# The first queries behind the first keys, and the routing weights turned between the down products

## What was changed

The query weights are loaded by SyncE behind the first tail, where ScalarE issued them before. TensorE makes the first half of the first keys, turns the first tokens, makes the second half of the keys and then the queries; the idle matmuls between these are gone. One VectorE instruction less cleans the normalised tokens. At the end, the first SiLU of hidden jobs goes ahead of the last copies of job 4, and the products of hidden jobs, their turns and their copies have a new order. Where 64 small matmuls spread the weights over partitions, VectorE now writes each weight 32 times over, two jobs at a time, and TensorE turns the result by one transpose for each job. Three of the four pairs of weights, and the hidden values of jobs 4 and 7, are turned between down products.

```diff
--- before.py
+++ after.py
@@ -55,10 +55,11 @@
...
 JOB_BANKS = ((7, 7), (7, 7), (7, 4), (4, 5), (4, 5), (0, 1), (2, 3), (0, 1))
-TURN_BANKS = (6, 4, 5, 4, 5, 6, 2, 0)
-TURN_ORDER = (0, 1, 2, 5, 3, 4, 6, 7)
-HIDDEN_ORDER = {0: 1, 1: 1, 2: 1, 5: 2, 6: 3, 3: 4, 4: 4, 7: 5}
-WT_BANKS = (6, 7, 1, 3)
+TURN_BANKS = (6, 4, 5, 4, 2, 6, 3, 0)
+TURN_ORDER = (0, 1, 2, 5, 3, 6, 4, 7)
+HIDDEN_ORDER = {0: 1, 1: 1, 2: 2, 5: 3, 3: 4, 6: 5, 7: 6, 4: 7}
+WEIGHED_ORDER = (1, 2, 3, 3, 4, 4, 5, 5)
+WT_BANKS = (6, 4, 6, 1)
 DOWN_BANK = 5
@@ -162,7 +163,9 @@
...
         ctx_head = room_h[:, 0:HEADS * KH * HEAD].rearrange("p (b k t) -> p b k t", b=HEADS, k=KH)
-        k_sb = sb("k_sb", [128, 2, KH, CW])
+        room_k = sb("room_k", [128, max(2 * KH * CW, JOBS * 128)])
+        k_sb = room_k[:, 0:2 * KH * CW].rearrange("p (b j t) -> p b j t", b=2, j=KH)
+        w_rep = room_k[:, 0:JOBS * 128].rearrange("p (g e f) -> p g e f", g=JOBS, e=GE)
         room_v = sb("room_v", [128, max(2 * CH * NH * VW, JOBS * SUB * 128)])
@@ -201,7 +204,6 @@
...
         wsum = sb("wsum", [S, 1])
-        w_halves = sb("w_halves", [128, E // 2])
 
@@ -279,6 +281,7 @@
...
             sp.dma_start(ctx_tail[:, 0, 1, 0:TAIL], ctx_in[0, :, 1, HEAD:T]).then_inc(s.tail_in[0], 16)
+            sp.dma_start(wqT[:], wq_in).then_inc(wq_in_, 16)
             sp.wait_ge(x_own_in, 16)
@@ -377,7 +380,6 @@
...
             act.dma_start(early[:], early_in).then_inc(early_done, 16)
-            act.dma_start(wqT[:], wq_in).then_inc(wq_in_, 16)
             act.wait_ge(ident_ready, 1)
@@ -526,6 +528,9 @@
...
                             early_saved(2 + c, 1)
+                        if c == 1:
+                            nc.scalar.activation(warm[:], ident[0:1, 0:1], ACT.Silu)
+                            silu_early(slice(0, FIRST))
 
@@ -544,21 +549,18 @@
...
 
-                silu_early(slice(0, FIRST))
                 nc.scalar.activation(sh_gu[:, 0], sh_gu[:, 0], ACT.Silu).then_inc(s.silu_ready, 1)
...
                 nc.scalar.activation(warm[:], ident[0:1, 0:1], ACT.Exp)
-                for j in range(FIRST - 1):
+                tokens_turned(NT - 1)
+                for j in range(FIRST):
                     hidden_turned(j)
-                tokens_turned(NT - 1)
-                hidden_turned(2)
-                hidden_turned(5)
                 exp_logits(NT - 1)
...
                 silu_late(7)
-                for j in (3, 4, 6, 7):
+                for j in TURN_ORDER[FIRST:]:
                     hidden_turned(j)
@@ -613,8 +615,7 @@
...
                     dst, src = xh[:, i0:i1], xn[:, i0:i1]
-                    step(nc.vector.tensor_scalar(dst, src, 0.0, None, ALU.min))
-                    nc.vector.scalar_tensor_tensor(out=dst, in0=src, scalar=0.0, in1=dst, op0=ALU.max, op1=ALU.add
+                    nc.vector.scalar_tensor_tensor(out=dst, in0=src, scalar=0.0, in1=src, op0=ALU.min, op1=ALU.max
                                                    ).then_inc(xh_ready, 1)
@@ -734,7 +735,6 @@
...
                     nc.vector.memset(cand[:, E:], TOP_SENTINEL)
-                    nc.vector.memset(w_halves[:], 0.0)
                     step(nc.vector.memset(ones[:], 1.0))
@@ -820,32 +820,54 @@
...
                 dve.wait_ge(s.silu_ready, 1)
-                hidden_early(slice(0, FIRST))
+                hidden_early(slice(0, 2))
+                dve.wait_ge(s.silu_ready, 2)
+                hidden_shared()
                 token_raw(last)
...
                 token_moments(last)
+                hidden_early(slice(2, 3))
                 token_first(last)
                 hidden_late(5)
+                dve.wait_ge(s.silu_ready, 3)
+                hidden_early(slice(3, 4))
+                for stage in range(3):
+                    route(last, stage)
                 hidden_late(6)
-                dve.wait_ge(s.silu_ready, 3)
-                hidden_early(slice(FIRST, EARLY))
-                hidden_shared()
-                route(last, 0)
-                route(last, 1)
+                dve.wait_ge(s.pos_psum, 1)
+
+                def repeat_weights(i):
+                    for half in range(2):
+                        experts = slice(half * E // 2 + 2 * GE * i, half * E // 2 + 2 * GE * (i + 1))
+
+                        def repeated(a):
+                            return a.unsqueeze(2).to_broadcast([S, 2 * GE, FS])
+
+                        nc.vector.scalar_tensor_tensor(
+                            out=w_rep[half * OWN:half * OWN + S, 2 * i:2 * i + 2].rearrange("p g e f -> p (g e) f"),
+                            in0=repeated(PS[0:S, M_BANK, experts]), scalar=CAP - 0.5, in1=repeated(wtok[:, experts]),
+                            op0=ALU.is_lt, op1=ALU.mult).then_inc(s.weights_ready, 1)
+
+                repeat_weights(0)
                 hidden_late(7)
-                route(last, 2)
-                dve.wait_ge(s.pos_psum, 1)
-                for half in range(2):
-                    experts = slice(half * E // 2, (half + 1) * E // 2)
-                    nc.vector.scalar_tensor_tensor(out=w_halves[half * OWN:half * OWN + S], in0=PS[0:S, M_BANK, experts], scalar=CAP - 0.5,
-                                                   in1=wtok[:, experts], op0=ALU.is_lt, op1=ALU.mult).then_inc(s.weights_ready, 1)
-                for i in range(JOBS // 2):
+
+                def weigh_hidden(jobs):
+                    i, at = jobs.start // 2, jobs.start % 2 * 128
                     dve.wait_ge(s.wT_psum, i + 1)
-                    dve.wait_ge(s.hT_saved, max(TURN_ORDER.index(2 * i), TURN_ORDER.index(2 * i + 1)) + 1)
-                    nc.vector.tensor_tensor(
-                        hT[:, 2 * i:2 * i + 2], hT[:, 2 * i:2 * i + 2],
-                        PS[:, WT_BANKS[i], 0:256].rearrange("p (g t) -> p g t", g=2).unsqueeze(2).to_broadcast([128, 2, SUB, 128]),
-                        ALU.mult).then_inc(s.hw_ready, 1)
+                    dve.wait_ge(s.hT_saved, max(TURN_ORDER.index(j) for j in range(jobs.start, jobs.stop)) + 1)
+                    size = jobs.stop - jobs.start
+                    factors = PS[:, WT_BANKS[i], at:at + size * 128].rearrange("p (g t) -> p g t", g=size)
+                    nc.vector.tensor_tensor(hT[:, jobs], hT[:, jobs], factors.unsqueeze(2).to_broadcast([128, size, SUB, 128]),
+                                            ALU.mult).then_inc(s.hw_ready, 1)
+
+                weigh_hidden(slice(0, 1))
+                weigh_hidden(slice(1, 2))
+                repeat_weights(1)
+                hidden_early(slice(4, 5))
+                for i in range(1, JOBS // 2):
+                    weigh_hidden(slice(2 * i, 2 * i + 2))
+                    if i + 1 < JOBS // 2:
+                        repeat_weights(i + 1)
                 dve.wait_ge(s.y_psum, 1)
@@ -989,12 +1011,25 @@
...
                     stay_awake(10, S_BANK)
+
+                    def first_keys(k):
+                        for j in range(KH):
+                            ins = mm(PS[:, K_BANK[j], 0:TAIL], wk_raw[:, k, j * 128:(j + 1) * 128], ctx_tail[:, 0, k, 0:TAIL],
+                                     start=(k == 0), stop=(k == KH - 1))
+                            if k == KH - 1:
+                                ins.then_inc(s.k_psum, 1)
+
+                    pe.wait_ge(wk_half_in, 16)
+                    pe.wait_ge(tail_half_in, 16)
+                    first_keys(0)
                     pe.wait_ge(xh_ready, 1)
...
                     ins.then_inc(xT_psum, 1)
-                    stay_awake(2, S_BANK)
+                    pe.wait_ge(wk_in_, 16)
+                    pe.wait_ge(s.tail_in[0], 16)
+                    first_keys(1)
                     bank_next(q_saved, 1)
@@ -1002,20 +1037,7 @@
...
                     ins.then_inc(q_psum, 1)
-                    stay_awake(4, S_BANK)
-                if not general:
-                    pe.wait_ge(wk_half_in, 16)
-                    pe.wait_ge(tail_half_in, 16)
-                    for k in range(KH):
-                        if k == 1:
-                            pe.wait_ge(wk_in_, 16)
-                            pe.wait_ge(s.tail_in[0], 16)
-                        for j in range(KH):
-                            ins = mm(PS[:, K_BANK[j], 0:TAIL], wk_raw[:, k, j * 128:(j + 1) * 128], ctx_tail[:, 0, k, 0:TAIL],
-                                     start=(k == 0), stop=(k == KH - 1))
-                            if k == KH - 1:
-                                ins.then_inc(s.k_psum, 1)
-                else:
+                if general:
                     project_keys(0, 0)
@@ -1140,18 +1162,13 @@
...
                 turn_tokens(last)
-                turn_hidden(2)
-                pe.wait_ge(s.hT_saved, 1)
-                turn_hidden(5)
                 pe.wait_ge(s.xnT_ready, NT)
                 logits(last)
+                turn_hidden(2)
+                pe.wait_ge(s.h_ready, HIDDEN_ORDER[5])
                 gate_up(7, 0)
                 gate_up(7, 1)
```

(45 more changed lines are left out.)

## What the kernel has to compute

```python
def block(x, ctx, mask):                      # x 8x56x256, ctx 8x1500x256
    q = proj(layernorm(x), Wq, bq)            # 16 heads of 16
    k, v = proj(ctx, Wk, bk), proj(ctx, Wv, bv)
    p = softmax(where(mask, clip(q @ k.T / 4, -50, 50), -50))
    x = x + layernorm(scale * ((p @ v) @ Wo.T + bo)) * gamma + beta
    t = layernorm(x).reshape(-1, 256)
    w, ids = grouped_topk(sigmoid(t @ gate_w), bias)     # 64 experts, 6 of 4 groups
    valid = position_of_token_in_expert(ids) < CAP       # CAP = 48
    y = sum_over_experts(w * valid * ((silu(t @ w_gate[e]) * (t @ w_up[e])) @ w_down[e]))
    return x + y + (silu(t @ ws_gate) * (t @ ws_up)) @ ws_down
```

## Where the time went without the edit

| what | value |
|---|---|
| median of three executions | 147.93 us (147.68 to 148.08) |
| the profiled execution | 147.7 us, its span 145.1 us |
| TensorE, VectorE, ScalarE busy | 133.7, 87.7, 79.2 us |
| query weights: issued by ScalarE, to landing | 1.18 us, 5.1 us |
| two halves of the first tail: issued by SyncE, median to landing | 1.65 and 2.60 us, 6.2 us |
| first key product starts | 9.18 us |
| first scores start | 12.96 us |
| last routing pick starts (0.20 us) | 126.89 us |
| down products | 130.13 to 140.71 us |
| granted TensorE clock from 0 to 142 us | 1.00 in every stretch read |

### Its profile

The page is one execution under the profiler, slowest core; times in us unless marked ns, Lnnn a source line. Parts: engine busy times, 40 slices in busy tenths (PEclk is TensorE's granted clock), DMA queues, the critical chain, the costliest instruction groups (busy, mean ns, idle before and its releaser), DMA issues.

```text
span 145.1 us, 4218 instructions; the slowest of 8 cores (144.6 to 145.1 us)
## 1 busy us (share of the span) xinstructions
PE 133.7 (92%) x1748; PEld 88.4 (61%) x1748; DVE 87.7 (60%) x294; ACT 79.2 (55%) x133; POOL 10.7 (7%) x24
## 2 busy tenths in 40 slices
PE   5999998998999989999999999999989897989980
PEld 5985666765767756756666556575544345566640
DVE  1564882899364981689872068677248879855010
ACT  4005959359776679667567648665534848610010
POOL 7204000000000210000310000011000011000000
PEclk9999999999999999999999999999999999999998
DMA  4799999999999999999999100059999999700000
GB/s 107 202 298 318 299 349 304 334 317 328 329 322 309 347 312 327 322 307 314 294 318 304 61 5 2 5 125 325 268 269 324 350 319 315 311 15 7 0 5 27
DMA packets 7455, 34.07 MB, mean 235 GB/s; under 512 B 878, under 2 KB 3350, under 8 KB 5766
## 3 DMA queue, kind: packets, MB, share of 16 engines
q1 hardware_dynamic: 7142, 33.45, 73.2%
q10 hardware_dynamic: 288, 0.28, 0.8%
HBM read 33.67 MB, written 0.06 MB: 233 GB/s over the span
## 4 chain that ended last, share of the span: by engine, by line
PE 76%; DVE 11%; ACT 6%; issue 3%; POOL 1%; POOLq 0%; ACTq 0%; DVEq 0%
PE PS L975 14%; PE PS L894 12%; PE PS L883 10%; PE PS L911 9%; PE PS L1184 7%; PE PS L929 6%; PE PS L987 4%; PE PS L938 2%; PE PS L1014 2%; PE PS L1034 2%; ACT p_sb L417 2%; PE PS L982 1%; PE PS L960 1%; PE PS L1173 1%; DVE rden L657 1%
## 5 line engine op out<-in xcount | busy, mean ns | idle before, releaser
L417 ACT ACTIVATE p_sb<-PS,sc_bias,sc_scale 125x896 f32<-125x896 f32 (+1 forms) x24 | 26.3, 1096 | 17.9 <-PE PS L911 17.9
L642 DVE TENSOR_SCALAR p_sb<-p_sb 125x896 f32<-125x896 f32 (+1 forms) x24 | 15.0, 624 | 24.5 <-ACT p_sb L417 24.4
L894 PE MATMUL PS<-wv_raw,ctx_tail 128*125 128x256 f32 (+1 forms) x96 | 25.2, 396 | 0.0
L975 PE MATMUL PS<-w_slots,ownT 128*64 128x384 f32 x112 | 20.5, 496 | 0.8 <-ACT room_q L455 0.5
L883 PE MATMUL PS<-ctx_tail,wk_raw 128*128 128x376 f32 x56 | 20.6, 491 | 0.0
L894 PEld LDWEIGHTS PS<-wv_raw,ctx_tail 128*125 128x125 f32 (+1 forms) x96 | 16.7, 187 | 4.0 <-ACT k_sb L398 0.6
L911 PE MATMUL PS<-q_bd,k_sb 32*125 32x112 f32 (+1 forms) x384 | 16.9, 290 | 1.3 <-ACT k_sb L398 1.1
L929 PEld LDWEIGHTS PS<-p_sb,room_v 125*32 125x32 f32 (+1 forms) x768 | 10.9, 109 | 9.9 <-issue 8.1
L392 ACT ACTIVATE room_h<-room_h 128x1124 f32<-128x1124 f32 x14 | 15.9, 1137 | 0.0
L314 POOL TENSOR_TENSOR rstd<-var_eps,neg_half 112x1 f32<-112x1 f32 (+1 forms) x10 | 7.2, 722 | 109.7 <-DVE var_eps L606 109.7
L911 PEld LDWEIGHTS PS<-q_bd,k_sb 32*125 32x125 f32 (+1 forms) x384 | 12.7, 183 | 3.9 <-ACT k_sb L398 1.4
(11 more groups left out here) (148 smaller groups left out, 150.8 us busy)
## 6 DMA issues: line engine op xcount, KB each, us to landing
w_slots<-in_wgu SPq DMA_DIRECT2D x7, 1536.0 KB, 12.4
room_h<-in_ctx SPq DMA_DIRECT2D x8, 1124.0 KB, 10.6
w_slots<-in_wd SPq DMA_DIRECT2D x4, 1536.0 KB, 17.3
ctx_tail<-in_ctx SPq DMA_DIRECT2D x7, 376.0 KB, 8.5
room_h<-in_wgu SPq DMA_DIRECT2D x1, 1536.0 KB, 7.9
pack<-in_pack SPq DMA_DIRECT2D x1, 1168.5 KB, 17.1
ctx_tail<-in_ctx SPq DMA_DIRECT2D x2, 188.0 KB, 6.2
x_sb<-in_x SPq DMA_DIRECT2D x1, 336.0 KB, 7.3
```

The source lines that it names most:

```text
L417: nc.scalar.activation(p_sb[0:r, n % 2].rearrange("p (g x) -> p g x", g=NG4), PS[0:r, S_BANK:S_BANK + GR, 0:KH * PAIR], ACT.Exp, bias=sc_b ...
L642: nc.vector.tensor_scalar(p, p, EXP_MIN, EXP_MAX, ALU.max, ALU.min).then_inc(s.p_ready, 1)
L894: ins = mm(PS[0:rows[c], K_BANK[half], c % 2 * H:(c % 2 + 1) * H], ctx_tail[:, w % TAILS, k, keys], wv_raw[:, k], start=(k == 0), stop=(k ...
L975: ins = mm(PS[half * OWN:(half + 1) * OWN, JOB_BANKS[j][u], 0:JW], ownT[:, k], weights[:, half, u, k], start=(k == 0), stop=(k == KH - 1))
```

## Measured

The kernel now needs 14.8% more time.

The changed kernel takes 170.33 us (median of four executions, 169.42 to 170.49) against 147.90 us before: 1.148 times, 95% interval 1.143 to 1.153. In each of these four executions two or four of the eight cores had a mean granted TensorE clock between 0.81 and 0.83; so this ratio compares disturbed executions with undisturbed ones, and it can't be read without that.

What follows compares the result with a forecast made beforehand. The prediction took TensorE as the limit at both ends once its inputs stand. It summed +0.1 us in the head and -0.7 + 1.6 + 0.1 in the tail to +1.1 us, giving 149.0 us, range 148.1 to 149.8.

Steps and rivals of the forecast that it cites:

- 0.1 us at the first scores: Head: the first scores would start near 13.1 us, about 0.1 us later than before.
- 1.0 us at the end of the kernel: Tail: products end near 141.7 instead of 140.7 us, from -0.7, +1.6 and +0.1 of small waits.
- half the keys, the turn and the other half come first: Head: this work precedes the queries on TensorE; keys last to about 9.8 us, queries to 10.7.
- The start of the scores: Head: queries end at 10.7 us, the same 2.4 us on VectorE follow, scores start near 13.1.
- The last positions: Tail, routing: they would come about 0.4 us earlier, near 127.4 us.
- a copy now ahead of it: Tail, routing: ScalarE's copy of job 2 now stands ahead of the exponential; no separate size given.
- the 0.56 us product of job 7: Tail, routing: VectorE loses this product from the routing chain, 0.56 us.
- 2.0 were expected: Tail: from last positions near 127.4 us to down products near 129.4: repeats 0.9, product 0.55, weighing 0.5.
- two repeats of 256 columns: Tail, after the last positions: 0.9 us, estimated by the 0.56 us of a product of 384.
- The down products were to start 0.7 us earlier: Tail: down products would start near 129.4 us instead of 130.13, 0.7 us sooner.
- The turns between them: Tail: 12 turns between down products, at 0.133 us each, add 1.6 us to 10.58 us of products.

## Review

### Why the prediction was wrong

The prediction was 149.0 us, range 148.1 to 149.8. The measured median was 170.33.

**The main cause.** The time came out at 170 us because some cores' TensorE clock fell to 0.81 in every one of the four executions. What let this happen was the removal of six idle matmuls, which the kernel before ran around its first queries. In the kernel before, these six taken out alone put 7 of 8 executions at 165.3 to 165.8 us, with two or four cores at a mean clock of 0.82 to 0.83 (in the profiled one at 0.81 from 12 us on); with them 0 of 11 were on the same chip, and 1 of 22 in all (166.3 us). In the changed kernel, eight idle matmuls put in ahead of the first keys and behind the turn of the first tokens left none of 10 executions at 0.81 (with and without the later wait filled), and without them it was 5 of 10. The 22.4 us are thus about 1 us of order, and the rest is clock: in one and the same execution a core at full clock spans 145.7 us and one at 0.817 spans 167.4. That all four executions of the result held such cores is in part the draw: of six later ones of the same kernel one did, and the other five took about 152 us.

**The step that failed.** The prediction added 0.1 us at the first scores and 1.0 us at the end of the kernel to the time before. The sum was made of durations at full clock, read from a kernel whose clock was 1.00 in every stretch, and it took that clock over without a term for it. It said of the head only that "half the keys, the turn and the other half come first" and that the scores start "about 0.1 us later". It gave no price to the idle matmuls that went, nor to the wait that the new order sets before the scores. Both had one: up to 22 us through the clock at 0.81, and 1.5 us through a spell at 0.50.

**The wait before the scores.** The start of the scores was worked out rightly (queries done near 10.7 us, 2.4 us more on VectorE, scores near 13.1; on core 1 the queries were done at 10.60 and the scores started at 13.16, with TensorE idle for 1.54 us ahead of them; over all cores they started at 13.05 to 13.81). The cost of this idle time was not: on some cores it is followed by about 3.3 us at 1.2 GHz from 15 us on, 1.5 us of time. With the wait filled by eight idle matmuls no core of eight had this spell, in two kernels; with the wait left in, three to five of eight had it in four kernels: the changed one, the kernel before with the new order of keys and queries alone, the changed one with only the earlier waits filled, and the changed one with the load of the query weights put back. The Trainium skill ("TensorE: Matmul & The Clock Gate", the part on the HAM clock gate) says that the clock is gated down to half when TensorE has been idle and comes back with activity; the 0.50 behind the wait agrees, on the cores that had it.

**The end of the kernel.** On core 1 its terms were each off by half a microsecond, and the errors cancelled. The last positions were to come 0.4 us earlier; their comparison with the capacity came 1.06 us earlier (126.51 against 127.57). Of this 0.28 us is the exponential, which started at 121.81 against 122.09, although a copy now ahead of it had been expected to hold it up; 0.47 us is the routing chain behind it, which lost the 0.56 us product of job 7 as counted; and 0.31 us lies between the pick and the comparison, since a product of the shared expert (0.65 us), which TensorE had made between the pick and the last positions, was now made before the pick. From the comparison to the first down product it took 2.16 us, where 2.0 were expected (0.9 us for two repeats of 256 columns, which the rate of the product quoted for it would put at 0.75, and which took 0.86). The down products were to start 0.7 us earlier and started 1.24 us earlier. The turns between them were to add 1.6 us, and with waits the phase grew by 2.2 us (12.79 against 10.58). Net +0.97 us, where +1.0 was forecast: the sum is right by luck, not its terms. What the sum lacked is again the clock. From 125 to 129 us TensorE of core 1 was busy for 3.51 us before:

```profile
125.00:129.00 4.00, 3.51 (x58) 2.79 (x59) 2.27 (x11) 1.72 (x4) 0.00 (x0) 1.00 0.29 114
```

and for 2.44 us after:

```profile
125.00:129.00 4.00, 2.44 (x16) 1.21 (x16) 3.77 (x13) 1.31 (x3) 0.00 (x0) 1.00 0.01 5
```

Core 1 itself stayed at full clock, but with the new end of the kernel 26 of 56 profiled cores (seven profiles) drop to half clock around the start of the down products; with the old one none of 24 did (three profiles). One of the things the change took out there is the 64 small matmuls, 1.95 us of TensorE's work. That the thinner stretch is what brings this spell was read from the traces and not tried by filling it. The new end of the kernel put alone into the kernel before cost 1.9 us (149.91 us), where 1.0 had been forecast for it.

**Size of the parts without the 0.81.** Five later executions of the changed kernel held no such core and took 151.3 to 152.1 us, 1.026 times the time before: +1.0 us of order, and up to two spells of 1.5 us each on the slowest core, which give 145.8 + 3.0 = 148.8 us of span, as its cores 3 and 4 show. Against their 151.7 us the forecast of 149.0 would have been 2.7 us short as well, by these spells.

**What stays open.** Taking the idle matmuls out makes the 0.81 frequent, but which execution falls isn't decided by them, nor how often exactly. On one and the same chip the old order of keys and queries without them fell in 7 of 8 executions, and the new order without them in 2 of 13 (the changed kernel, and the same with the query weights' load put back to ScalarE); so the order or something that goes with it counts too, and on that chip the new order by itself would not have shown what the idle matmuls are worth. By what means they keep the clock up was not shown. The busy time from 6 to 8 us doesn't tell it: a core of the kernel before was busy for 1.21 of these 2 us and kept its clock, and in the changed kernel one busy for 1.91 us fell while one busy for 1.72 us didn't. The place of the query weights' load wasn't separated as a second influence: with it put back, 1 of 7 executions was at 0.81.

### What to carry to other kernels

Before a filler matmul is removed, or a dense run of small ones replaced by few, treat TensorE's clock as a term of the sum: try the removal by itself, and price a new wait by the clock behind it, not by its own length. Time such a change in many executions and list the clock of every core, since one execution of each kernel could have shown 146.9 us for the variant that took 165.5 us in most of them.
